# Normalised rows split into fp16 halves and turned by DMA transposes, with the queries in three fp16 products: an attention and expert kernel on one core

## The chip, the core and the metric

One core of a Trainium2 chip runs the whole kernel. Its engines are PE (TensorE, matrix products and transposes), DVE (VectorE), ACT (ScalarE), POOL (GpSimd) and SP (SyncE, which here only issues DMAs). They run their own instruction streams and wait for each other through semaphores. The metric is the device time of one execution in microseconds, as the median of several runs. All times below are microseconds unless they are marked otherwise.

## The reference

The input x is 4 x 1024 tokens of 256 features, the context 4 x 77 keys of 256. Cut to what matters:

```
def xattn(q, k, v):                     # 16 heads of 16
    qh, kh, vh = (proj(q, Wq, bq), proj(k, Wk, bk), proj(v, Wv, bv))
    scores = abs(einsum('bhsd,bhtd->bhst', qh, kh) / sqrt(16))
    out = einsum('bhst,bhtd->bhsd', softmax(scores), vh)
    return concat_heads(out) @ Wo.T + bo

def ffn(x):                             # 8 experts of 256 -> 1024 -> 256, top 2
    probs = softmax(x @ w_router)
    weights = top-2 of probs, as a mask times their values
    h = gelu(einsum('te,ieh->tih', x, w1) + b1)
    return sum over experts of weights * (einsum('tih,ihe->tie', h, w2) + b2)

x = x + tanh(g_xattn) * xattn(layernorm(x), ctx, ctx)
x = x + tanh(g_ffn)   * ffn(layernorm(x))
```

## The kernel before

The kernel has three phases. The setup (to about 20 us) loads and turns the attention weights, projects the keys and values of the context, and makes the queries of the first two pairs of tiles. The attention phase runs over 16 pairs of tiles of 128 tokens, j = 0 to 15; a pair is 256 tokens. The expert phase then takes the tokens sorted by expert, in full tiles of 256 rows and smaller ones, and is bound by PE's products.

The attention phase is written out engine by engine. Each engine has two functions, `even(j)` and `odd(j)`, that `pipeline` calls for j = -2 to 15; what stands in them works on several pairs at once, so in step j an engine may make the norm of pair j + 2, the queries of pair j + 1, the scores of pair j, the output projection of pair j - 2, the routing of pair j - 3 and the scatter of pair j - 4. The order of an engine's instructions is that of this code. `ready(engine, semaphore, j, n)` waits until a semaphore has counted the work of pair j. `exists` and `follows` say whether there is such a pair (`follows` leaves out pairs 0 and 1, which the setup serves).

The steps that the change and the prediction touch, with the lines of the profile:

- POOL, `even(j)`: `norm_factors` for the second norm of pair j - 3 (L782 var_eps, L784 neg_mean, L787 rstd) and L795 offset; L798 adds the gated bias to x_res; `norm_factors` for the first norm of pair j + 2 and L805, two instructions that write the normalised rows x_norm. `odd(j)`: `scatter_rows(j - 4)`, which makes the routed rows (L820 weighed, L822, L825) and sends them with four indirect DMAs (L833) to DRAM, to their expert's place.
- PE: `turn_normalised(j + 2)` in the odd part, four fp32 transposes of x_norm into a bank of PSUM (L1681, in a helper that turns other tiles too); in the even part the queries of pair j + 1 (L1851), eight fp32 products of 128x256 with Wq, which the names show as x_t since it lies in that tile until the experts need it.
- ACT: L945 `copy_normalised`, from the bank to xn_t in SBUF; L927 copies the queries to fp16 with their bias; L911 absolute values of the scores; L939 exponentials; L962 `normalise_row`, the second norm of a pair, which needs POOL's offset and rstd; L969 its fp16 high half in row; L950 the high half of a piece of the expert weights.
- DVE: L1144 the low half of such a piece (128x1024, with two inputs in SBUF, twice a pair); L1285 the low half of the normalised rows in row; L1183 the shares that weighed needs; L1107 and L1113 the sums of the softmax.
- SP: L714 the load of x_res for pair j - 1 in the odd part; L701 the store of x_res, L704 the load of x_in and L102 of two pieces of weights in the even part.

Of the kernel before, what the change touches and what calls it, by code (L numbers as in the profile page):

```python
# [22 lines left out]
F16 = mybir.dt.float16  # L23
# [124 lines left out]
def setup_phase(nc, t, k):  # L148

    banks = k.banks  # L150
    with ExitStack() as ctx:
# [44 lines left out]
        with nc.Block() as block:  # L196
# [27 lines left out]
            def _(act):  # L224
# [11 lines left out]
                act.wait_ge(bias_done, 1)  # L236
                act.activation(k.bias_t[:], banks[:, 2, 0:n_bias + 3 * KC], ACT.Copy).then_inc(bias_sb, 1)
                act.wait_ge(bias_sb, 1)
# [6 lines left out]
                for c in range(KC):  # L245
                    act.activation(
                        k.wq_t[:, c].rearrange("p (o r q) -> p o r q", o=KC, q=BAND),
                        banks[:, WQ, c * D:(c + 1) * D].rearrange("p (r o q) -> p o r q", o=KC, q=BAND),
                        ACT.Copy).then_inc(wq_sb, 1)
                act.wait_ge(k.xt_ps, 1)  # L250
# [14 lines left out]
                act.wait_ge(wt_done, 4)  # L265
                act.activation(k.wo_t[:].rearrange("p c o -> p (c o)"), banks[:, WO], ACT.Copy).then_inc(wo_sb, 1)
                act.wait_ge(k.xt_ps, 2)
                act.activation(xn_t[1].rearrange("p c n -> p (c n)"), banks[:, XT[1]], ACT.Copy).then_inc(k.xt_sb, 1)
# [65 lines left out]
            def _(dve):  # L334
# [56 lines left out]
                for c in range(KC):  # L391
                    dve.scalar_tensor_tensor(k.q_lo[:, 0, c], banks[:, Q0, c * PAIR:(c + 1) * PAIR],
                                             k.bias_t[:, n_bias + c:n_bias + c + 1], k.q_hi[:, 0, c],
                                             ALU.add, ALU.subtract).then_inc(k.q_lo_sb, 1)

            @block.tensor
# [111 lines left out]
def main_phase(nc, t, k, out, routed):  # L508
# [13 lines left out]
    with ExitStack() as ctx:  # L522
# [3 lines left out]
        def sem(name):  # L526
            return ctx.enter_context(nc.semaphore(name))
# [94 lines left out]
        EARLY_OPS = 15  # L622
        b2_ld = sem("b2_ld")
        row_ld, meta_ld, meta_in = k.row_ld, k.meta_ld, k.meta_in
        row_hi, row_lo = sem("row_hi"), sem("row_lo")
# [15 lines left out]
        def small_experts(eng, kept, tile, q=0, parts=1):  # L641

            if isinstance(tile, int) and LOOP_TILES.stop <= tile < FULL_TILES:
                at = (tile - LOOP_TILES.stop) * parts + q
                for small in range(FULL_TILES + at, MAX_TILES, (FULL_TILES - LOOP_TILES.stop) * parts):
                    kept[small] = expert(eng, small)

        late_meta = top[:].rearrange("p i n -> p (i n)")[:, 0:2 * SB * (E + 1)].rearrange(
# [46 lines left out]
        with nc.Block() as block:  # L695
            @block.sync
            def _(sp):
# [12 lines left out]
                def odd(j):  # L710
                    if exists(j - 1):
                        ready(sp, norm2, j - 3, 2)
                        ready(sp, x2_st[(j - 1) % 2], (j - 1) // 2 - 1, 16)
                        sp.dma_start(x_res[:, (j - 1) % 2], x_rows[j - 1]).then_inc(x_res_ld[(j - 1) % 2], 16)  # L714

                def load_tile(j, pj):
# [60 lines left out]
            def _(pool):  # L777
# [14 lines left out]
                def even(j):  # L792
# [8 lines left out]
                    if follows(j + 2):  # L801
                        norm_factors(0, stats1, factors1, norm1, j + 2)
                        ready(pool, xt_ps, j + 1)
                        for tile in range(2):
                            pool.tensor_scalar(x_norm[:, tile], x_in[:, j % 2, tile], neg_mean[:, 0, tile, 0:1],  # L805
                                               rstd[:, 0, tile, 0:1], ALU.add, ALU.mult).then_inc(norm1, 1)

                def odd(j):
                    if exists(j - 4):
                        scatter_rows(j - 4)  # L810
# [96 lines left out]
            def _(act):  # L907
# [27 lines left out]
                def exponentials(i):  # L935
                    ready(act, av_ps, i - 1)
                    for g, (first, n) in enumerate(CHUNK_GROUPS):
                        ready(act, pt_ps, i, 3, g + 1)
                        act.activation(prob_t[:, first:first + n, :].rearrange("p c n -> p (c n)"), T[:, g, 0:n * P],  # L939
                                       ACT.Exp, scale=DH ** -0.5).then_inc(pt_sb, 1)  # L940

                def copy_normalised(j):
                    ready(act, xt_ps, j)
                    ready(act, q_ps, j - 1)
                    act.activation(xn_t[:].rearrange("p c n -> p (c n)"), NORM, ACT.Copy).then_inc(xt_sb, 1)  # L945

# [149 lines left out]
            def _(dve):  # L1096
# [138 lines left out]
                def plan_early():  # L1235

                    dve.wait_ge(xt_ps, PAIRS)
                    dve.tensor_tensor(upto, k.tile_no[:, 0:RUNS].unsqueeze(2).to_broadcast([P, RUNS, RUNS]),
# [346 lines left out]
            def _(pe):  # L1585
                def score_banks_free(i):
# [12 lines left out]
                    else:  # L1599
                        ready(pe, x2t_sb, j - 3)  # L1600
                        ready(pe, x2_sb, min(j - 2, PAIRS - 1))
                        ready(pe, xt_sb, min(j + 2, PAIRS - 1))
                        ready(pe, router, j - 3, ROUTER_OPS, 1)
# [73 lines left out]
                def turn_pair(dst, src, done):  # L1677
# [5 lines left out]
                    mm.then_inc(done, 1)  # L1683

                def turn_normalised(j):
                    ready(pe, norm1, j, 2)
                    ready(pe, xt_sb, j - 1)
                    turn_pair(NORM, x_norm, xt_ps)

# [138 lines left out]
                def even(j):  # L1828
# [30 lines left out]
                def odd(j):  # L1859
# [57 lines left out]
                router_logits(PAIRS - 1)  # L1917
                pe.wait_ge(xt_sb, PAIRS)
                second_layer(0, first, 0, 0)
# [21 lines left out]
def gated_cross_attention_and_experts(nc, t, out):  # L1941
    k = Kept()
    with ExitStack() as ctx:
# [33 lines left out]
        with ExitStack() as attn_ctx:  # L1977
# [3 lines left out]

            k.wq_t = k.x_t[:, 0].bitcast(F32).rearrange("p (c n) -> p c n", c=KC)
            k.wo_t = sba("wo_t", [P, KC, D])
            k.arena = sba("arena", [P, 2 * KC * PAIR + 2 * BATCH * KC * KEYS])
# [66 lines left out]
```

## Time and profile before

| | us |
|---|---|
| median of 3 runs | 649.09 (648.47 to 650.6) |
| the profiled execution | 648.03 |
| its span, first to last instruction | 646.2 |
| PE busy | 627.9 (97%) |
| DVE busy | 454.9 (70%) |
| ACT busy | 330.7 (51%) |
| POOL busy | 309.8 (48%) |

The granted clock of TensorE was 0.995 of full speed over the span. Busy shares are means over phases with different limits: the attention phase lies between about 20 and 250 us, the experts behind it. A time in brackets behind an instruction is the idle time of its engine just before it, with what ended it.

### The profile page before, as it was taken

The numbers are of one execution on the slowest core, as the hardware profiler recorded it, in microseconds if no ns is written. First come the engines' busy times: TensorE is split into PE (matmuls) and PEld (weight loads), VectorE is DVE, ScalarE is ACT, GpSimd is POOL, SyncE is SP. The second block draws the span as 40 slices with busy tenths as digits, with TensorE's granted clock in tenths as the row PEclk, the third lists the DMA queues.
The fourth block names the chain that finished last, engine by engine and source line by source line (L and its number), as shares of the span: only waits on it lengthen the run. The fifth ranks groups of instructions, "written<-read, shape, count | busy, mean of one in ns | idle before, by whom it ended". The sixth has DMA issues, their size and how long they took to land.

```text
span 646.2 us, 20962 instructions
## 1 busy us (share of the span) xinstructions
PE 627.9 (97%) x6637; PEld 555.1 (86%) x6638; DVE 454.9 (70%) x1320; ACT 330.7 (51%) x741; POOL 309.8 (48%) x420
## 2 busy tenths in 40 slices
PE   7899999999999999999999999999999999999994
PEld 6699999999999989888888888888888888888762
DVE  4687888888888897799765646555565647777662
ACT  4668787777877785723242323333232424444431
POOL 6423477777777555776352423333242433333332
PEclk9999999999999999999999999999999999999997
DMA  6144345455554448333954333333343344433311
GB/s 207 42 137 158 117 157 158 149 173 165 168 169 137 133 136 229 89 82 68 201 75 63 51 50 49 51 51 53 50 59 53 44 58 60 53 52 40 43 19 13
DMA packets 86469, 62.43 MB, mean 97 GB/s; under 512 B 49249, under 2 KB 82087, under 8 KB 86247
## 3 DMA queue, kind: packets, MB, share of 16 engines
q1 hardware_dynamic: 73279, 43.47, 25.9%
q0 software_dynamic: 12992, 17.68, 16.5%
q8 instruction: 58, 0.95, 0.7%
q14 instruction: 36, 0.29, 0.2%
q10 hardware_dynamic: 104, 0.04, 0.0%
HBM read 28.07 MB, written 24.17 MB: 81 GB/s over the span
## 4 chain that ended last, share of the span: by engine, by line
PE 56%; DVE 1%; issue 1%; DMA 0%; POOLq 0%; DVEq 0%
PE banks L1761 20%; PE banks L1744 19%; PE banks L1794 9%; PE banks L1780 7%; DMA out_dram<-prob_t,meta 0%; POOLq L695 0%; DVE v_area L1279 0%; PE banks L1714 0%; DVE prob_t L1295 0%; DVE prob L1277 0%; DVE row L1285 0%; DVE prob L1309 0%; DVE v_area L1311 0%; PE banks L1681 0%; DVE prob_t L1299 0%
## 5 line engine op out<-in xcount | busy, mean ns | idle before, releaser
L992 ACT ACTIVATE stage<-banks,bias_t 128x256 f32<-128x256 f32 x200 | 83.8, 470 | 166.2 <-PE banks L1744 159.3
L1761 PE MATMUL banks<-w,prob 128*128 x800 | 132.4, 273 | 0.6 <-DVE v_area L1311 0.6
L1744 PE MATMUL banks<-x_t,w_hi 128*128 128x256 f16 x800 | 132.6, 273 | 0.0
L871 POOL DMA_INDIRECT out_dram<-prob_t,meta x46 | 75.8, 1647 | 99.1 <-DVE prob_t L1299 83.9
L1761 PE MATMUL banks<-w,v_area 128*128 x400 | 109.1, 273 | 0.0
L1744 PE MATMUL banks<-x_t,w_lo 128*128 128x256 f16 x400 | 109.1, 273 | 0.0
L1761 PEld LDWEIGHTS banks<-w,prob 128*128 128x128 f16 x800 | 78.1, 98 | 9.9 <-issue 0.8
L1744 PEld LDWEIGHTS banks<-x_t,w_hi 128*128 x800 | 78.1, 98 | 9.2
L1002 ACT ACTIVATE stage<-banks,bias_t 128x128 f32<-128x128 f32 (+1 forms) x168 | 49.6, 346 | 68.5 <-PE banks L1780 68.3
L833 POOL DMA_INDIRECT routed<-row,pos x64 | 70.5, 1102 | 27.9 <-issue 14.6
L1673 PEld LDWEIGHTS banks<-v_area,prob_t 128*128 128x128 f32 x640 | 74.0, 192 | 4.3 <-DVE attn L1126 0.7
L1673 PE MATMUL banks<-v_area,prob_t 128*128 128x34 f32 (+1 forms) x640 | 77.2, 277 | 0.3 <-DVE attn L1126 0.3
L1780 PEld LDWEIGHTS banks<-x_t,w_hi 128*128 x672 | 54.4, 98 | 20.7 <-issue 0.3
L1279 DVE TENSOR_TENSOR v_area<-stage,prob 128x512 f16<-128x512 f32 x100 | 69.5, 695 | 3.4
L1295 DVE SCALAR_TENSOR_TENSOR prob_t<-banks,arena 128x256 f32<-128x256 f32 x50 | 21.0, 421 | 69.8 <-PE banks L1761 68.1
L1780 PE MATMUL banks<-x_t,w_hi 128*128 128x128 f16 (+1 forms) x672 | 67.1, 211 | 0.0
L857 POOL DMA_INDIRECT out_dram<-prob_t,meta x21 | 32.1, 1531 | 68.6 <-DVE prob_t L1330 57.0
L1794 PE MATMUL banks<-w,prob 128*128 x168 | 63.2, 381 | 0.5
L1107 DVE TENSOR_REDUCE top<-prob 128x16 f32<-128x1232 f32 x32 | 45.8, 1431 | 20.8 <-ACT prob L911 20.8
L1780 PE MATMUL banks<-x_t,w_lo 128*128 128x128 f16 (+1 forms) x336 | 60.3, 210 | 0.0
L1277 DVE CAST prob<-stage 128x512 f16<-128x512 f32 x100 | 43.5, 435 | 15.5 <-ACT stage L992 13.8
L1654 PE MATMUL banks<-ident,prob 128*128 128x128 f32 x320 | 51.2, 274 | 0.1
(262 smaller groups left out, 1245.5 us busy)
## 6 DMA issues: line engine op xcount, KB each, us to landing
stage<-in_L_ffn_w_dram SPq DMA_DIRECT2D x32, 512.0 KB, 4.2
x_in<-in_x_dram SPq DMA_DIRECT2D x16, 256.0 KB, 3.9
x_res<-in_x_dram SPq DMA_DIRECT2D x16, 256.0 KB, 3.8
out_dram<-x_res SPq DMA_DIRECT2D x16, 256.0 KB, 2.8
routed<-turned SPq DMA_DIRECT2D x9, 265.0 KB
out_dram<-prob_t,meta POOLq DMA_INDIRECT x67, 3.9
routed<-row,pos POOLq DMA_INDIRECT x64, 3.3
arena<-in_L_ffn_b_dram SPq DMA_DIRECT2D x1, 1024.0 KB, 4.9
```

The costliest lines, as they stand in the source:

```text
L833: pool.indirect_dma_start(routed[:, :], bass.IndirectOffsetOnAxis(ap=pos[:, held, tile, choice:choice + 1], axis=0), row[:, held, tile], N ...
L871: pool.indirect_dma_start(out[:, :], bass.IndirectOffsetOnAxis(ap=meta_of(j, pj)[:, b, E:E + 1].bitcast(U32), axis=0), y[:, pj, b], None, ...
L992: ins = act.activation(hid[:, c], H[:, q, c % PER * SLOTS:(c % PER + 1) * SLOTS], ACT.Gelu_apprx_tanh, bias=k.bias_t[:, bass.ds(e * HC + c ...
L1002: ins = act.activation(small_part(hid_flat, q)[:, c * P:c * P + n], H[:, q, c * P:c * P + n], ACT.Gelu_apprx_tanh, bias=k.bias_t[:, bass.d ...
L1107: dve.tensor_reduce(top_part(i, 0), prob[:, i % 2, 0:SCORES].rearrange("p (h k) -> p h k", k=KEYS), AX.X, ALU.max).then_inc(top_sb, 1)
L1279: dve.tensor_tensor(h_lo[:, pj, part], hid[:, part], h_hi[:, pj, part], ALU.subtract)\
L1654: pe.matmul(T[:, g, c * P:(c + 1) * P], prob[:, i % 2, (first + c) * P:(first + c + 1) * P], k.ident[:], is_transpose=True, start=(c == 0) ...
L1673: mm = pe.matmul(V[:, first * VW:(first + n) * VW], prob_t[:, c, :], k.v_rows[:, b, c, 0:n * VW], start=(c == 0), stop=(c == PCH - 1), ski ...
L1744: mm = pe.matmul(H[:, q, c % PER * SLOTS:(c % PER + 1) * SLOTS], w[:, bass.ds(e, 1), i, c * P:(c + 1) * P].rearrange("p a n -> p (a n)"), ...
L1761: mm = pe.matmul(Y[pj][:, b * D:(b + 1) * D], h[:, pj, c, b * P:(b + 1) * P], w[:, bass.ds(e, 1), c, :].rearrange("p a n -> p (a n)"), sta ...
L1780: mm = pe.matmul(H[:, q, c % PER * P:c % PER * P + rows], w[:, bass.ds(e, 1), i, c * P:(c + 1) * P].rearrange("p a n -> p (a n)"), x[:, i] ...
L1794: mm = pe.matmul(Y[p][:, 0:width], h[p][:, c * P:(c + 1) * P], k.w2[:, bass.ds(e, 1), c].rearrange("p a i n -> p (a i n)")[:, 0:width], st ...
```

## The change

The normalised rows of pairs 2 to 15 are no longer turned by PE. ACT makes their fp16 high half and POOL the low half (the difference), both into one tile that lies where Wq lay, and SP issues two DMA transposes a pair that write the turned halves into xn_t, from SBUF to SBUF. The queries of these pairs become three fp16 products in place of an fp32 one: high half of Wq with both halves of the rows, low half of Wq with the high half. Wq and its bias are scaled by 64 ahead of the split, and the exponentials' scale is divided by 64. The halves of Wq are made at the end of the setup, by ACT and DVE. PE's transposes, ACT's copy and their waits go; POOL's x_norm waits for the low half of the pair before.

```diff
@@ sp odd(j)
+                    if follows(j + 2):
+                        ready(sp, xn_lo_sb, j)
+                        ready(sp, q_ps, j + 1)
+                        for tile in range(2):
+                            sp.dma_start_transpose(xn_halves[:, :, tile * P:(tile + 1) * P], k.xn_rows[:, tile])\
+                                .then_inc(xn_ld, 16)
@@ pool even(j), odd(j)
-                        ready(pool, xt_ps, j + 1)
+                        if j == 0:
+                            pool.wait_ge(xt_ps, 1)
+                        ready(pool, xn_lo_sb, j - 1)
...
                 def odd(j):
+                    if follows(j + 2):
+                        ready(pool, xn_hi_sb, j)
+                        pool.tensor_tensor(xn_lo, x_norm[:], xn_hi, ALU.subtract).then_inc(xn_lo_sb, 1)
                     if exists(j - 4):
                         scatter_rows(j - 4)
@@ act
-                def copy_normalised(j):
-                    ready(act, xt_ps, j)
-                    ready(act, q_ps, j - 1)
-                    act.activation(xn_t[:].rearrange("p c n -> p (c n)"), NORM, ACT.Copy).then_inc(xt_sb, 1)
+                                       ACT.Exp, scale=DH ** -0.5 / W_SCALE).then_inc(pt_sb, 1)
+
+                def high_normalised(j):
+                    if j == HEAD_PAIRS:
+                        act.wait_ge(k.wq_halves, 2)
+                        ready(act, q_ps, j - 1)
+                    ready(act, norm1, j, 2)
+                    ready(act, xn_ld, j - HEAD_PAIRS - 1, 32)
+                    act.activation(xn_hi, x_norm[:], ACT.Copy).then_inc(xn_hi_sb, 1)
@@ act odd(j)
+                    if j > 0 and follows(j + 2):
+                        high_normalised(j + 2)
                     if exists(j):
                         absolute_scores(i)
                     if j == 0:
                         copy_chunks(0)
                         copy_top(i - 1)
                         copy_chunks(3)
+                        high_normalised(j + 2)
...
-                    if exists(j + 2):
-                        copy_normalised(j + 2)
                     if token_tile(i - 1):
                         exponentials(i - 1)
@@ pe
-                        ready(pe, xt_sb, j + 1)
+                        ready(pe, xn_ld, j + 1 - HEAD_PAIRS, 32)
                         for o in range(KC):
+                            n = 0
                             for c in range(KC):
-                                mm = pe.matmul(PROJ[:, o * PAIR:(o + 1) * PAIR], k.wq_t[:, c, o * P:(o + 1) * P],
-                                               xn_t[:, c], start=(c == 0), stop=(c == KC - 1))
+                                for w, x in ((k.wq_hi, c), (k.wq_lo, c), (k.wq_hi, KC + c)):
+                                    mm = pe.matmul(PROJ[:, o * PAIR:(o + 1) * PAIR], w[:, c, o * P:(o + 1) * P],
+                                                   xn_halves[:, x], start=(n == 0), stop=(n == 3 * KC - 1))
+                                    n += 1
                         mm.then_inc(q_ps, 1)
...
-                    if exists(j + 2):
-                        turn_normalised(j + 2)
@@ setup
+                act.wait_ge(wq_sb, KC)
+                act.activation(k.wq_hi, k.wq_t[:], ACT.Copy).then_inc(k.wq_halves, 1)
...
+                dve.wait_ge(k.wq_halves, 1)
+                dve.tensor_tensor(k.wq_lo, k.wq_t[:], k.wq_hi, ALU.subtract).then_inc(k.wq_halves, 1)
```

ACT's instructions in the middle of the attention phase, from the exponentials of one tile (prob_t) to those of the next. Before:

```order
L939 ACTIVATE prob_t<-banks 128x256 [waits pt_ps]
L911 ACTIVATE prob<-banks 128x1232 [waits pt_ps,score_ps]
L950 ACTIVATE w<-stage 128x4x256 [waits stage_ld0]
L933 ACTIVATE top_t<-banks 128x128 [waits pt_ps,top_ps]
L986 ACTIVATE turned<-banks 128x512 [waits row_lo,x2t_ps]
L950 ACTIVATE w<-stage 128x4x256 [waits stage_ld1]
L945 ACTIVATE xn_t<-banks 128x512 [waits q_ps,xt_ps]
L939 ACTIVATE prob_t<-banks 128x512 [waits pt_ps,av_ps]
L939 ACTIVATE prob_t<-banks 128x512 [waits pt_ps]
L939 ACTIVATE prob_t<-banks 128x256 [waits pt_ps]
```

After, where x_t<-x_norm is the high half of the normalised rows:

```order
L961 ACTIVATE prob_t<-banks 128x256 [waits pt_ps]
L970 ACTIVATE x_t<-x_norm 128x2x256 [waits xn_ld,norm1]
L933 ACTIVATE prob<-banks 128x1232 [waits pt_ps,score_ps]
L975 ACTIVATE w<-stage 128x4x256 [waits stage_ld0]
L955 ACTIVATE top_t<-banks 128x128 [waits pt_ps,top_ps]
L1011 ACTIVATE turned<-banks 128x512 [waits row_lo,x2t_ps]
L975 ACTIVATE w<-stage 128x4x256 [waits stage_ld1]
L961 ACTIVATE prob_t<-banks 128x512 [waits pt_ps,av_ps]
L961 ACTIVATE prob_t<-banks 128x512 [waits pt_ps]
L961 ACTIVATE prob_t<-banks 128x256 [waits pt_ps]
```

The step on the normalised rows has moved from behind the second piece of weights to ahead of the absolute values, and it waits for x_norm and for the transposes of the pair before, no longer for PE.

POOL's instructions from x_norm to the offset of the second norm. Before:

```order
L805 TENSOR_SCALAR x_norm<-x_in,neg_mean,rstd 128x256 [waits xt_ps,factors1]
L805 TENSOR_SCALAR x_norm<-x_in,neg_mean,rstd 128x256
L820 TENSOR_TENSOR weighed<-mask,share 128x32 [waits shared]
L822 COPY row<-token_no 128x2
L825 TENSOR_TENSOR row<-weighed 128x2x8 [waits row_sb]
L833 DMA routed<-row,pos 35072x265 [waits places,row_lo,row_sb,row_hi]
L833 DMA routed<-row,pos 35072x265 x3
L782 TENSOR_SCALAR var_eps<-mv 128x2 [waits norm2,stats2]
L784 TENSOR_SCALAR neg_mean<-mv 128x2
L787 TENSOR_TENSOR rstd<-var_eps,minus_half 128x2 [waits factors2]
L795 TENSOR_TENSOR offset<-neg_mean,rstd 128x2 [waits factors2]
```

After, where x_t<-x_norm,x_t is the low half:

```order
L824 TENSOR_SCALAR x_norm<-x_in,neg_mean,rstd 128x256 [waits xn_lo_sb,factors1]
L824 TENSOR_SCALAR x_norm<-x_in,neg_mean,rstd 128x256
L830 TENSOR_TENSOR x_t<-x_norm,x_t 128x2x256 [waits xn_hi_sb]
L842 TENSOR_TENSOR weighed<-mask,share 128x32 [waits shared]
L844 COPY row<-token_no 128x2
L847 TENSOR_TENSOR row<-weighed 128x2x8 [waits row_sb]
L855 DMA routed<-row,pos 35072x265 [waits places,row_lo,row_sb,row_hi]
L855 DMA routed<-row,pos 35072x265 x3
L799 TENSOR_SCALAR var_eps<-mv 128x2 [waits norm2,stats2]
L801 TENSOR_SCALAR neg_mean<-mv 128x2
L804 TENSOR_TENSOR rstd<-var_eps,minus_half 128x2 [waits factors2]
L812 TENSOR_TENSOR offset<-neg_mean,rstd 128x2 [waits factors2]
```

The low half, with its wait for ACT's high half, now stands between x_norm and the scatter of routed rows, and the four indirect DMAs and the factors of the second norm stand behind it.

SP's issues of a pair. Before:

```order
L714 DMA x_res<-in_x_dram 128x2x256 [waits x2_st0,norm2]
L701 DMA out_dram<-x_res 128x2x256 [waits x2_sb]
L704 DMA x_in<-in_x_dram 128x2x256 [waits norm1]
L102 DMA stage<-in_L_ffn_w_dram 128x1024 [waits w_lo] x2
L714 DMA x_res<-in_x_dram 128x2x256 [waits x2_st1,norm2]
```

After:

```order
L725 DMA x_res<-in_x_dram 128x2x256 [waits x2_st1,norm2]
L730 DMA_TRANSPOSE xn_t<-x_t 128x4x128 [waits q_ps,xn_lo_sb]
L730 DMA_TRANSPOSE xn_t<-x_t 128x4x128
L712 DMA out_dram<-x_res 128x2x256 [waits x2_sb]
L715 DMA x_in<-in_x_dram 128x2x256 [waits norm1]
L102 DMA stage<-in_L_ffn_w_dram 128x4x256 [waits w_lo] x2
L725 DMA x_res<-in_x_dram 128x2x256 [waits x2_st0,norm2]
```

Two transposes stand behind the load of x_res and ahead of the store, and wait for the low half and for the queries of the pair before.

## Rows read from the trace of the kernel before

**Rows 1.** Busy us by engine (count), granted clock, DMA share, GB/s, in two stretches.

```profile
core 0: us, PE busy (x) PEld busy (x) DVE busy (x) ACT busy (x) POOL busy (x), PEclk, DMA share, GB/s
...
60.30:75.30 15.00, 15.00 (x173) 14.01 (x172) 12.30 (x41) 11.70 (x21) 6.59 (x13) 1.00 0.38 123
...
100.00:120.00 20.00, 20.00 (x235) 18.60 (x234) 16.39 (x58) 15.84 (x30) 15.56 (x27) 1.00 0.57 175
```

**Rows 2.** One piece of the chain that ended last: start, us, what.

```profile
271.22 2.62 PE banks L1744 x24
```

**Rows 3.** PE's timeline: start, us, line, operation, tiles, shapes, count.

```profile
32.99 1.94 PE L1851 MATMUL banks<-xn_t,x_t 128*128 128x256 f32 x8
...
103.30 1.97 PE L1851 MATMUL banks<-xn_t,x_t 128*128 128x256 f32 x8
105.11 0.60 PE L1681 MATMUL banks<-ident,attn 128*128 128x128 f32 x4
...
113.11 0.63 PE L1681 MATMUL banks<-ident,x_norm 128*128 128x128 f32 x4
113.58 0.60 PE L1654 MATMUL banks<-ident,prob 128*128 128x128 f32 x4
...
118.29 1.97 PE L1851 MATMUL banks<-xn_t,x_t 128*128 128x256 f32 x8
```

**Rows 4.** ACT's timeline, in the first pairs and in a later one.

```profile
27.06 0.64 ACT L923 ACTIVATE v_area<-banks 128x136 f32<-128x136 f32 x3
...
102.15 1.08 ACT L962 ACTIVATE turned<-x_res,offset,rstd 128x256 f32<-128x256 f32 x2
...
103.55 0.62 ACT L969 ACTIVATE row<-turned 128x512 f16<-128x512 f32 x1
105.31 0.84 ACT L927 ACTIVATE arena<-banks,bias_t 128x256 f16<-128x256 f32 x2 [1.14 <-PE banks L1851]
...
108.07 1.24 ACT L911 ACTIVATE prob<-banks 128x1232 f32<-128x1232 f32 x1
```

**Rows 5.** POOL's timeline, in an early pair and in a later one.

```profile
61.14 1.09 POOL L805 TENSOR_SCALAR x_norm<-x_in,neg_mean,rstd 128x256 f32<-128x256 f32 x2
...
104.16 2.14 POOL L805 TENSOR_SCALAR x_norm<-x_in,neg_mean,rstd 128x256 f32<-128x256 f32 x2
108.03 0.24 POOL L820 TENSOR_TENSOR weighed<-mask,share 128x32 f32<-128x32 f32 x1 [1.74 <-DVE share L1183]
...
109.40 1.11 POOL L833 DMA_INDIRECT routed<-row,pos  x1 [0.82 <-POOL row L825]
...
112.09 1.59 POOL L833 DMA_INDIRECT routed<-row,pos  x1 [0.30 <-issue]
113.98 0.96 POOL L833 DMA_INDIRECT routed<-row,pos  x1 [0.30 <-issue]
115.02 0.24 POOL L782 TENSOR_SCALAR var_eps<-mv 128x2 f32<-128x2 f32 x1
...
116.53 1.27 POOL L798 TENSOR_TENSOR x_res<-x_res,gated_bo 128x512 f32<-128x512 f32 x1
```

**Rows 6.** DVE's timeline of the same pair: the instructions with two inputs in SBUF.

```profile
104.73 1.22 DVE L1144 SCALAR_TENSOR_TENSOR w<-stage,w 128x1024 f16<-128x1024 f32 x1
...
108.88 0.66 DVE L1285 TENSOR_TENSOR row<-turned,row 128x512 f16<-128x512 f32 x1
...
111.63 1.22 DVE L1144 SCALAR_TENSOR_TENSOR w_lo<-stage,w_hi 128x1024 f16<-128x1024 f32 x1
```

**Rows 7.** Transposes by line (ns min/median/max), a DMA issue, landings in us.

```profile
L730 SPq DMA_TRANSPOSE x_t<-routed x21: 1177/1200/2017, 509.1 to 613.8; - x21
...
113.54 0.40 SPq L701 DMA_DIRECT2D out_dram<-x_res  x1
...
x_in<-in_x_dram SPq DMA_DIRECT2D x16, 256.0 KB, 3.9
...
spread_top<-spread_top SPq DMA_DIRECT2D x2, 40.0 KB, 2.1
```

More of the change, by code:

```diff
@@ L236, in _ @@
                 act.wait_ge(bias_done, 1)
-                act.activation(k.bias_t[:], banks[:, 2, 0:n_bias + 3 * KC], ACT.Copy).then_inc(bias_sb, 1)
+                act.activation(k.bias_t[:, 0:n_bias], banks[:, 2, 0:n_bias], ACT.Copy)
+                act.activation(k.bias_t[:, n_bias:n_bias + KC], banks[:, 2, n_bias:n_bias + KC], ACT.Copy, scale=W_SCALE)
+                act.activation(k.bias_t[:, n_bias + KC:n_bias + 3 * KC], banks[:, 2, n_bias + KC:n_bias + 3 * KC], ACT.Copy)\
+                    .then_inc(bias_sb, 1)
                 act.wait_ge(bias_sb, 1)
@@ L248, in _ @@
                         banks[:, WQ, c * D:(c + 1) * D].rearrange("p (r o q) -> p o r q", o=KC, q=BAND),
-                        ACT.Copy).then_inc(wq_sb, 1)
+                        ACT.Copy, scale=W_SCALE).then_inc(wq_sb, 1)
                 act.wait_ge(k.xt_ps, 1)
@@ L623, in main_phase @@
         b2_ld = sem("b2_ld")
+        xn_hi_sb, xn_lo_sb, xn_ld = sem("xn_hi_sb"), sem("xn_lo_sb"), sem("xn_ld")
         row_ld, meta_ld, meta_in = k.row_ld, k.meta_ld, k.meta_in
@@ L646, in small_experts @@
                     kept[small] = expert(eng, small)
+        xn_halves = xn_t[:].rearrange("p c n -> p (c n)").bitcast(F16).rearrange("p (c n) -> p c n", c=2 * KC)
+        xn_hi, xn_lo = k.xn_rows[:, :, 0:D], k.xn_rows[:, :, D:2 * D]
         late_meta = top[:].rearrange("p i n -> p (i n)")[:, 0:2 * SB * (E + 1)].rearrange(
@@ L939, in exponentials @@
                         act.activation(prob_t[:, first:first + n, :].rearrange("p c n -> p (c n)"), T[:, g, 0:n * P],
-                                       ACT.Exp, scale=DH ** -0.5).then_inc(pt_sb, 1)
-                def copy_normalised(j):
-                    ready(act, xt_ps, j)
-                    ready(act, q_ps, j - 1)
-                    act.activation(xn_t[:].rearrange("p c n -> p (c n)"), NORM, ACT.Copy).then_inc(xt_sb, 1)
+                                       ACT.Exp, scale=DH ** -0.5 / W_SCALE).then_inc(pt_sb, 1)
[6 more added lines that the diff above has]
+                    act.activation(xn_hi, x_norm[:], ACT.Copy).then_inc(xn_hi_sb, 1)
                 def high_half(j, half):
@@ L1235, in plan_early @@
                 def plan_early():
-                    dve.wait_ge(xt_ps, PAIRS)
+                    dve.wait_ge(xn_lo_sb, PAIRS - HEAD_PAIRS)
                     dve.tensor_tensor(upto, k.tile_no[:, 0:RUNS].unsqueeze(2).to_broadcast([P, RUNS, RUNS]),
@@ L1601, in score_banks_free @@
                         ready(pe, x2_sb, min(j - 2, PAIRS - 1))
-                        ready(pe, xt_sb, min(j + 2, PAIRS - 1))
                         ready(pe, router, j - 3, ROUTER_OPS, 1)
@@ L1683, in turn_pair @@
                     mm.then_inc(done, 1)
[L1685 to L1688, printed above, removed]
                 def turn_attention(j):
@@ L1917, in _ @@
                 router_logits(PAIRS - 1)
-                pe.wait_ge(xt_sb, PAIRS)
                 second_layer(0, first, 0, 0)
@@ L1982, in gated_cross_attention_and_experts @@
             k.wq_t = k.x_t[:, 0].bitcast(F32).rearrange("p (c n) -> p c n", c=KC)
+            k.xn_rows = k.x_t[:, 0].rearrange("p (t n) -> p t n", t=2)
+            k.wq_hi, k.wq_lo = (k.x_t[:, 1, i * KC * D:(i + 1) * KC * D].rearrange("p (c n) -> p c n", c=KC)
+                                for i in range(2))
+            k.wq_halves = attn_ctx.enter_context(nc.semaphore("wq_halves"))
             k.wo_t = sba("wo_t", [P, KC, D])
```

## The prediction

> **What bounds the kernel now.** I read the table of stretches first, to see which engine is full where. PE is busy for all of 60.30 to 75.30 and of 100 to 120; GpSimd rises from 6.59 of 15 us to 15.56 of 20 between them, since the scatters of routed rows have begun by then [rows 1]. PE's own timeline then gives the length of a pair: one group of query products begins at 103.30 and the next at 118.29, so a pair takes 14.99 us, and PE issues back to back in between [rows 3]. PE sets the pace, but the other engines are close: the timelines of ScalarE (ACT) and GpSimd (POOL) say how close. ACT waits 1.14 us for the queries in a pair [rows 4], and POOL waits 1.74 us for VectorE's (DVE's) shares [rows 5]. The expert tiles that follow start when attention has ended and are not touched; what attention gains or loses reaches the end unchanged.
>
> **What PE gains.** Each pair of queries 2 to 15, 14 in all, drops eight fp32 products, 103.30 to 105.11 = 1.81 us, and four transposes of x_norm, 113.11 to 113.58 = 0.47 us [rows 3]. It adds twelve fp16 products of 128x256. The chain has 24 of the expert's products of that shape in 2.62 us, 0.109 each [rows 2], so twelve cost 1.31. PE is left with 14.99 - 1.81 - 0.47 + 1.31 = 14.02 us a pair: 0.97 less. That is an upper bound, worth having only while PE stays the last to arrive.
>
> **What ACT and POOL pay.** ACT loses a copy out of PSUM and gains a high half of the same 128x512 elements; the nearest row from SBUF to fp16 is row<-turned, 0.62 us [rows 4]. ACT's sum hardly moves, but its place does: the copy stood behind both weight halves, with PE's transposes ahead of it, and the high half stands before the scores' absolute values, right behind the exponentials. POOL gains a subtraction of 128x512 with two inputs in SBUF; the nearest row is x_res<-x_res,gated_bo with 1.27 us, the same shape and kind but for its fp16 operands [rows 5]. It stands at the head of the odd half, before the scatter, and waits for ACT's high half. Queued behind that wait are weighed, the four indirect DMAs and the factors of the second norm, and for these factors ACT waits at normalise_row. That closes a loop through two engines which before was open at this point:
>
> ACT from normalise_row to the end of the exponentials is 102.15 to 108.07 = 5.92; less the wait of 1.14, less a gap of 0.14 between 102.15 + 1.08 and the next instruction, and less 0.1, by which an instruction follows ahead of the end that a row shows, 4.54 [rows 4]. High half: 0.52, the 0.62 less the same 0.1. Low half: 1.27. POOL from weighed to the first indirect DMA: 108.03 to 109.40 = 1.37. From there to var_eps: 109.40 to 115.02 = 5.62, in which the third DMA took 1.59 and the fourth 0.96, so 4.99 without that hold. From var_eps to the end of offset, where x_res begins: 115.02 to 116.53 = 1.51 [rows 5]. Sum: 4.54 + 0.52 + 1.27 + 1.37 + 4.99 + 1.51 = 14.20; with three handovers between engines at 0.05 (ACT began 105.31 when PE's queries ended 105.27 [rows 3, 4]) 14.35.
>
> To this come holds. The first x_norm of a pair took 2.14 - 0.55 = 1.59 us at 104.16, while DVE's low_half of 1.22 us ran beside it from 104.73; at 61.14, with no such neighbour, the two took 1.09, 0.55 each [rows 5, 6]. The third indirect DMA began at 112.09 within the low_half of 111.63 and was longer by 0.63. So a POOL instruction is held while a DVE instruction with two SBUF tensors runs. The Trainium skill, SBUF — State Buffer, section Who interferes with whom, has it as a rule: a DVE instruction with two SBUF inputs contends with a GpSimd instruction that reads SBUF, and whichever comes first holds the shared ports for its whole length; the trace agrees with its 1.59 against 0.55. By that rule the new low half is one more instruction that can block and be blocked, and it speaks against putting it on GpSimd in a full pair; the sum by the rule is the one with holds.
>
> The new low half starts when ACT's high half is done, about when DVE splits the normalised rows of the scatter (row<-turned,row, 0.66 [rows 6]), since both hang on the same stretch of ACT. I take that hold in full, 0.66 less some 0.13 of its tail, 0.53: the loop is 14.88. It would be 14.35 if the two miss each other, and 15.51 if the third DMA keeps its 0.63 as well. I leave that last one out: the loop's new place moves the DMAs by over 1 us against low_half.
>
> **DMA transposes.** SP gains two issues a pair, after the x_res load. The nearest row is the transpose that loads expert tiles, 1.200 us each [rows 7]; its data come from DRAM, these from SBUF. The landing is bounded by 2.1 us (40 KB, SBUF to SBUF) and 3.9 (256 KB from DRAM), from the issue; these carry 128 KB each. Together they take 1.20 + (2.1 to 3.9) = 3.3 to 5.1 after the low half. In a full pair the low half ends some 1.9 us behind the exponentials (108.07 + 1.9 = 110), so that the rows are there at 113.3 to 115.1, and queries are wanted at 118.29 less 0.97: hidden, with 2 to 4 us to spare. Queued behind on SP is the store at 113.54 [rows 7], then x_in and weight loads. By 110 + 2.4 = 112.4 the two are issued; cover would be gone above 1.8 us an issue.
>
> In the first pair of the new kind there is no cover. ACT's value copies end at 27.70 [rows 4]; high half, low half and the two transposes need 0.6 + 1.3 + 3.3 to 5.1 more, so 32.9 to 34.7, and PE wanted these queries at 32.99 [rows 3]. I take 0.7 late. The bias copies, wq_hi and wq_lo of the setup are half a dozen short instructions under the weight loads; I cost them at nothing, and about 1 us if that cover were not there.
>
> **Sum.** Pairs before the scatters: four at 0.97 = 3.9, less 0.7 for the first: 3.2. Then some nine pairs at 14.99 - 14.88 = 0.11: 1.0. Together 4.2. The profiled execution took 648.03 (span 646.2); 648.03 - 4.2 = 643.8. The median of the runs is 1.06 above that execution, so **645 us** as a median. A change of about 0.3% (1.95 us) is what a measurement of this kernel can tell from none.
>
> **Rivals.**
> *PE stays the bound.* If low half and DVE miss each other and the loop closes faster than my rows add up, 14.02 a pair holds for all: 3.2 + 9 x 0.97 = 11.9 us, a median near 637. For it speaks that my 14.35 is made of rows with waits in them; against it that POOL has 15.56 of 20 us busy already and gets 1.3 a pair more. 0.10.
> *Par.* The loop is 15.0 to 15.5, or the transposes land 3 us late in the first pair, and the early gain goes back: 647.1 to 651. The row at 15.51 with holds gives 3.2 - 9 x 0.52 = -1.5, 650.6. 0.18.
> *Slower: the loop falls into low_half.* The loop decides which POOL instruction meets DVE's low_half (1.22 us, twice a pair). If the first indirect DMA, or rstd and offset behind it, begin within one, each pair pays up to 1.22 - 0.13 = 1.09 on the loop. At 15.97 a pair nine pairs lose 8.8, less 3.2: 5.6, a median of 654.7; with both caught 17.06 and a median of 664. It decides from a loop of 14.99 + 3.2 / 9 = 15.35 us on, 0.47 above my sum. For it speaks that a hold of this kind stands in the pair now; against it that an engine held falls behind and so out of step with the next. One hold 0.12, both 0.10; a transpose of over 3 us an issue on SP, which would come out as high, is in these.
>
> **Chances.** Forecast 0.50 (643 to 647), PE bound 0.10, par 0.18, slower 0.22. The range takes the forecast, par, one hold, and the near part of the case with PE as bound: 640 to 657. Left out are both holds and most of the full saving, under 0.2. Faster by over 0.3%: 0.50 + 0.10 = 0.60. Within: the part of par up to 651, 0.17. Slower: 0.23.
>
> **What the profile after would show.** Right: query products begin less than 14.99 us apart, near 14.9, from the fifth pair on; the gap between the twelve products' start and the next group is 1.31; PE has idle time in 100 to 120; ACT waits for POOL at normalise_row; the low half takes 1.3 to 1.9 us; the transposes are on no chain. Wrong: a low half far from 1.27, transposes of over 1.8 us, or a full PE in that stretch. If fp16 operands make GpSimd's subtraction slower than 1.7 us, the case with holds comes in.

## The result

The changed kernel takes 652.31 us as a median (648.73 to 659.48, 26 runs) against 649.05 (26 runs): a ratio of 1.0054, 95% interval 1.0037 to 1.0071. It is slower by half a per cent; 645 had been forecast, with a faster kernel as the likely sign. The profiled execution took 651.99, its span 650.1 us (before 648.03 and 646.2).

Three rows of the page answer to the table of before: PE's and POOL's busy time, and the clock in 40 slices, each the granted share of full speed in tenths.

```profile
PE 625.2 (96%) x6637; PEld 551.7 (85%) x6638; DVE 462.1 (71%) x1321; ACT 328.6 (51%) x744; POOL 326.3 (50%) x434
...
PEclk9999998989898989999999999999999999999998
```

POOL has 16.5 us more to do; its fourteen low halves take 19.5. What was not expected is the second line: from the seventh slice to the fifteenth, of 16.25 us each, every other one is below 0.9. Over the span the granted clock is 0.983 (before 0.995). The view of stretches, with the columns of [rows 1], shows what goes ahead of a fall:

```profile
90.00:240.00 150.00, 145.21 (x1665) 134.51 (x1661) 131.93 (x429) 112.45 (x214) 113.13 (x173) 0.94 0.58 168
...
166.00:168.00 2.00, 1.27 (x25) 1.11 (x26) 2.00 (x6) 2.00 (x7) 1.89 (x3) 1.00 0.04 6
168.00:170.00 2.00, 2.00 (x38) 1.81 (x31) 1.88 (x8) 1.73 (x4) 1.25 (x3) 1.00 0.92 271
170.00:172.00 2.00, 2.00 (x14) 2.00 (x14) 1.53 (x2) 1.77 (x3) 1.74 (x4) 0.61 0.36 124
172.00:174.00 2.00, 2.00 (x7) 1.62 (x6) 1.97 (x6) 1.54 (x2) 1.13 (x2) 0.54 0.43 88
174.00:176.00 2.00, 2.00 (x19) 1.91 (x18) 1.28 (x5) 0.00 (x0) 1.70 (x2) 1.00 0.60 179
```

From 90 to 240 us PE is busy for 145.21 of 150 us, and the mean clock is 0.94; before it was 149.77 and 1.00. PE stands still for 0.7 us between 166 and 168. It then works on, at full speed, and from about 170.4 to 173.8 at half, which is the lower of its two levels, 1.2 GHz in place of 2.4. PE's timeline shows the wait and its price, with the same work in the pair behind it for comparison:

```profile
163.55 1.47 PE L1873 MATMUL banks<-xn_t,x_t 128*128 128x256 f16 x12
164.86 0.60 PE L1706 MATMUL banks<-ident,attn 128*128 128x128 f32 x4
...
167.85 0.58 PE L1638 MATMUL banks<-arena 32*128 32x154 f16 x24 [0.72 <-DVE arena L1392]
168.42 2.68 PE L1698 MATMUL banks<-v_area,prob_t 128*128 128x34 f32 x20
170.91 0.30 PE L1666 MATMUL banks<-ident_bf,top 128*128 128x128 bf16 x1
171.00 1.06 PE L1706 MATMUL banks<-ident,turned 128*128 128x128 f32 x4
171.85 2.88 PE L1720 MATMUL banks<-wo_t,turned 128*128 128x256 f32 x8
174.57 0.95 PE L1734 MATMUL banks<-w_router,turned 128*128 128x8 f32 x8
...
180.13 1.47 PE L1873 MATMUL banks<-xn_t,x_t 128*128 128x256 f16 x12
...
183.63 0.58 PE L1638 MATMUL banks<-arena 32*128 32x154 f16 x24
...
186.46 0.60 PE L1706 MATMUL banks<-ident,turned 128*128 128x128 f32 x4
186.90 1.89 PE L1720 MATMUL banks<-wo_t,turned 128*128 128x256 f32 x8
188.63 0.95 PE L1734 MATMUL banks<-w_router,turned 128*128 128x8 f32 x8
...
194.19 1.47 PE L1873 MATMUL banks<-xn_t,x_t 128*128 128x256 f16 x12
```

The pair from 180.13 to 194.19 takes 14.06 us, and the query products 1.31 (163.55 to 164.86): both are what the prediction worked out for PE. The pair from 163.55 takes 16.58, which is 2.52 more. Of this, 0.80 has passed when the scores begin (167.85 - 163.55 = 4.30, against 183.63 - 180.13 = 3.50). The rest is half clock: the four transposes take 0.85 in place of 0.44, the output projection 2.72 in place of 1.73, and the attention values ahead of them 2.49 against 2.25 (184.14 to 186.39); with what lies between them it is 1.7 us. So a wait of 0.7 to 0.8 us costs two and a half.

Pairs alternate between the two kinds: 16.60, 14.05, 16.78, 14.06, 16.58, 14.06, 16.80 and 14.08 us from 102.06 to 225.07. Who is late is read from ACT and POOL, and from DVE, in the slow pair and in the fast one:

```profile
164.09 1.09 ACT L987 ACTIVATE turned<-x_res,offset,rstd 128x256 f32<-128x256 f32 x2 [1.59 <-POOL offset L812]
...
165.77 0.82 ACT L949 ACTIVATE arena<-banks,bias_t 128x256 f16<-128x256 f32 x2
...
168.94 0.63 ACT L970 ACTIVATE x_t<-x_norm 128x512 f16<-128x512 f32 x1 [0.27 <-POOL x_norm L824]
...
176.34 1.48 ACT L961 ACTIVATE prob_t<-banks 128x512 f32<-128x512 f32 x3 [2.70 <-PE banks L1684]
...
179.10 1.09 ACT L987 ACTIVATE turned<-x_res,offset,rstd 128x256 f32<-128x256 f32 x2
```

```profile
163.87 0.19 POOL L812 TENSOR_TENSOR offset<-neg_mean,rstd 128x2 f32<-128x2 f32 x1
164.02 1.31 POOL L815 TENSOR_TENSOR x_res<-x_res,gated_bo 128x512 f32<-128x512 f32 x1
...
169.66 1.58 POOL L830 TENSOR_TENSOR x_t<-x_norm,x_t 128x512 f16<-128x512 f32 x1 [0.74 <-ACT x_t L970]
...
178.87 0.20 POOL L812 TENSOR_TENSOR offset<-neg_mean,rstd 128x2 f32<-128x2 f32 x1
...
185.16 1.16 POOL L830 TENSOR_TENSOR x_t<-x_norm,x_t 128x512 f16<-128x512 f32 x1 [1.58 <-ACT x_t L970]
...
194.94 0.23 POOL L812 TENSOR_TENSOR offset<-neg_mean,rstd 128x2 f32<-128x2 f32 x1
```

```profile
164.18 1.16 DVE L1233 TENSOR_TENSOR seen<-seen,chosen 128x8 bf16<-128x8 bf16 x1
...
166.88 0.87 DVE L1392 SCALAR_TENSOR_TENSOR arena<-banks,bias_t,arena 128x256 f16<-128x256 f32 x2
...
180.76 0.15 DVE L1233 TENSOR_TENSOR seen<-seen,chosen 128x8 bf16<-128x8 bf16 x1
```

This is, in the main, the loop that the prediction named. ACT waits 1.59 us for POOL's offset at normalise_row, its copies of the queries come late, DVE's low half of them (arena, L1392) too, and PE waits for that. DVE is late by itself too: its small addition seen took 1.16 us in place of 0.15, until POOL's x_res ended, and with little idle time from there on its low half of the queries begins 0.29 us behind the end of ACT's copies (166.59).

In the next pair ACT doesn't wait for POOL, since it is itself late behind the slow clock: it has waited 2.70 us for PE at 176.34. Its high half then keeps POOL waiting for 1.58 us, one of POOL's DMAs takes 1.54 in place of 0.97, and the offset comes 16.07 us behind the one before (178.87 to 194.94) in place of 15.00. So the fall delays the loop as well, and the pair behind this one has its wait again.

### The profile page after: what moved, and what is told of

Same layout as the page of the kernel before. It is cut to its first block, busy times and chain, and to the rows that moved or that the text cites. A ratio compares the mean times of both kernels' runs of the same rounds, so it can differ in the third digit from the quotient of the medians.

```text
span 650.1 us, 20995 instructions
## 1 busy us (share of the span) xinstructions
PE 625.2 (96%) x6637; PEld 551.7 (85%) x6638; DVE 462.1 (71%) x1321; ACT 328.6 (51%) x744; POOL 326.3 (50%) x434
## 3 DMA queue, kind: packets, MB, share of 16 engines
q0 software_dynamic: 12992, 17.68, 16.5%
## 4 chain that ended last, share of the span: by engine, by line
PE 55%; DVE 1%; issue 1%; DMA 0%; POOLq 0%; DVEq 0%
PE banks L1781 20%; PE banks L1764 19%; PE banks L1814 9%; PE banks L1800 7%; DMA out_dram<-prob_t,meta 0%; POOLq L706 0%; DVE v_area L1305 0%; PE banks L1734 0%; DVE prob_t L1321 0%; DVE prob L1303 0%; DVE row L1311 0%; DVE prob L1335 0%; DVE v_area L1337 0%; PE banks L1706 0%; DVE prob_t L1325 0%
## 5 line engine op out<-in xcount | busy, mean ns | idle before, releaser
L855 POOL DMA_INDIRECT routed<-row,pos x64 | 67.7, 1058 | 27.9 <-issue 14.6
L1698 PEld LDWEIGHTS banks<-v_area,prob_t 128*128 128x128 f32 x640 | 75.4, 195 | 5.3 <-DVE attn L1152 1.8
L1698 PE MATMUL banks<-v_area,prob_t 128*128 128x34 f32 (+1 forms) x640 | 78.9, 280 | 1.0 <-ACT prob_t L961 0.7
L961 ACT ACTIVATE prob_t<-banks 128x512 f32<-128x512 f32 (+1 forms) x96 | 45.4, 536 | 27.9 <-PE banks L1684 27.7
```

Source lines behind the costliest of these rows:

```text
L855: pool.indirect_dma_start(routed[:, :], bass.IndirectOffsetOnAxis(ap=pos[:, held, tile, choice:choice + 1], axis=0), row[:, held, tile], N ...
L1698: mm = pe.matmul(V[:, first * VW:(first + n) * VW], prob_t[:, c, :], k.v_rows[:, b, c, 0:n * VW], start=(c == 0), stop=(c == PCH - 1), ski ...
```

## The experiments

Two theories stood against each other: that the waits cost only their own length and the loop sets the mean (B), or that the fall of the clock behind them is what makes the kernel slower (A).

**Useless work on PE.**

```diff
                         for o in range(KC):
+                            for extra in range(4 if j >= 5 else 0):
+                                pe.matmul(PROJ[:, o * PAIR:(o + 1) * PAIR], k.wq_lo[:, extra % KC, o * P:(o + 1) * P],
+                                          xn_halves[:, KC + extra % KC], start=True, stop=True)
```

> The changed kernel with eight useless fp16 products of 128x256 ahead of each group of queries from the seventh pair on (their results are overwritten by the real ones), so that PE has 14.06 + 8 x 0.109 = 14.93 us of work in a pair in place of 14.06. Theory A (PE's short waits, 0.72 to 0.84 us once in two pairs, are followed by a stretch at half clock that costs 1.7 us): PE has hardly any wait left, the clock stays at full speed, pairs come at 14.96, and the kernel gets faster by work that does nothing: 645 to 648.5 us against 652.3 of the changed kernel. Theory B (the loop through ACT and POOL alone sets the mean of 15.3 us a pair, and the falls of the clock only fill its slack): 651.5 to 654 us, no faster.

Measured: 648.03 us (646.25 to 649.32, 12 runs), 0.9977 of the kernel before (0.9959 to 0.9995), 4.3 us less than the changed kernel without the useless products. The stretch has no fall:

```profile
90.00:240.00 150.00, 149.20 (x1804) 139.24 (x1802) 138.37 (x439) 115.51 (x220) 114.89 (x172) 1.00 0.59 171
```

PE has 0.87 us more to do in each pair and the kernel is faster. That can't be under B: it is the fall of the clock that costs, and work in the wait's place keeps it from falling. The loop through ACT and POOL is as long as it was: POOL's offsets come 14.89 to 14.97 us apart between 86.72 and 222.35, and 15.54 in two pairs, in which the second indirect DMA begins within DVE's low half of the weights:

```profile
156.57 1.53 POOL L855 DMA_INDIRECT routed<-row,pos  x1 [0.31 <-issue]
158.41 0.96 POOL L855 DMA_INDIRECT routed<-row,pos  x1 [0.30 <-issue]
```

```profile
156.04 1.21 DVE L1170 SCALAR_TENSOR_TENSOR w<-stage,w 128x1024 f16<-128x1024 f32 x1
```

The changed kernel has this hold in two of its nine pairs as well (1.54 us each), so it isn't what parts the two kernels.

With half as much useless work (`range(2 if j >= 5 else 0)`):

> The changed kernel with four useless products ahead of each group of queries from the seventh pair on (eight gave 648.0 us): PE has 14.5 us of work in a pair, the loop through ACT and POOL 14.96. Theory A (a wait of PE is followed by a stretch at half clock): waits of 0.4 to 0.9 us stay, fewer than in the changed kernel since PE is later; 648 to 652 us, between the two. If shorter waits are not followed by a fall, 647 to 648.5 us. Theory B would have had no effect of eight.

Measured: 648.11 us (645.05 to 650.2), 0.9985 (0.9965 to 1.0005), which lies in both of the ranges given for theory A; the waits were mostly shorter than the 0.4 to 0.9 expected. Here the pairs show the length of the loop by itself, since PE waits in each of them and the clock stays at full speed from 90 to 160 us: the scores begin at 89.38, 104.32, 119.27, 134.22 and 149.18, each behind a wait of 0.29 to 0.37 us, so 14.95 us apart:

```profile
89.38 0.58 PE L1638 MATMUL banks<-arena 32*128 32x154 f16 x24 [0.37 <-DVE arena L1392]
...
104.32 0.58 PE L1638 MATMUL banks<-arena 32*128 32x154 f16 x24 [0.29 <-DVE arena L1392]
...
119.27 0.58 PE L1638 MATMUL banks<-arena 32*128 32x154 f16 x24 [0.30 <-DVE arena L1392]
```

Falls come later, behind a wait of 0.61 at 164.58 and one of 0.28 at 226.02. So a short wait is not always followed by a fall, and no length parts those that are from those that are not.

**Less work on PE.**

```diff
+                        terms = 2 if j >= 5 else 3
...
-                                for w, x in ((k.wq_hi, c), (k.wq_lo, c), (k.wq_hi, KC + c)):
+                                for w, x in ((k.wq_hi, c), (k.wq_lo, c), (k.wq_hi, KC + c))[:terms]:
```

> The changed kernel without the product of Wq's high half with the rows' low half from the seventh pair on, which leaves that term out of the queries: PE has 14.06 - 0.44 = 13.62 us of work in a pair. Theory A: PE waits longer (1.3 us a pair if the loop is 14.96) and the falls of the clock stay or grow; the time is not below that of the changed kernel, 651 to 658 us. Theory B: the loop sets the pace, no change, 651.5 to 653. A third (PE's own work sets the pace where it is not waiting): 9 x 0.44 = 4 us faster, 648.

Measured: 651.48 us (649.23 to 652.41), 1.0033 (1.0018 to 1.0047). PE has 0.44 us less to do and nothing is gained: it waits 0.93 to 1.02 in place of 0.72 to 0.84, and pairs alternate between 16.6 or 16.7 and 13.9 or 14.0. This fits A and B alike; it excludes the third, that PE's own work sets the pace between its waits.

**The low half on DVE.** This shortens the loop and changes nothing for PE.

```diff
                 def odd(j):
-                    if follows(j + 2):
-                        ready(pool, xn_hi_sb, j)
-                        pool.tensor_tensor(xn_lo, x_norm[:], xn_hi, ALU.subtract).then_inc(xn_lo_sb, 1)
...
                         low_row(j - 3)
+                    if follows(j + 2):
+                        ready(dve, xn_hi_sb, j)
+                        dve.tensor_tensor(xn_lo, x_norm[:], xn_hi, ALU.subtract).then_inc(xn_lo_sb, 1)
```

> The changed kernel with the low half of the normalised rows made by DVE behind its low_row, in place of POOL. Theory A and the loop: without the low half's 1.2 to 1.6 us the loop through ACT and POOL is about 13.7 and PE's 14.06 sets the pace; no waits, the clock stays at full speed: 3.3 us less at the seventh pair's queries and so on, nine pairs at 14.06 in place of 15.34 = 11.5 and the fall at 232 gone = 2: 637 to 641 us. Rival (DVE is busy for over 9 of 10 us in places and becomes the bound): 645 to 650 us. Rival (transposes and not POOL are late): 651 or more.

Measured: 637.6 us (636.07 to 638.04), 0.9815 of the kernel before (0.9793 to 0.9837), faster than both. The stretch, the low half on DVE by its line (ns min/median/max), and a later group of query products:

```profile
90.00:220.00 130.00, 130.00 (x1568) 122.13 (x1568) 121.91 (x407) 106.52 (x203) 90.20 (x150) 1.00 0.68 186
```

```profile
L1439 DVE TENSOR_TENSOR x_t<-x_norm,x_t x14: 657/686/729, 27.6 to 202.6; 128x512 f16<-128x512 f32 x14
```

PE is busy for all of the 130 us, at full clock, and the groups of query products stand 14.06 us apart from 85.16 to 211.70. DVE makes the low half in 0.69 us at 94% busy (121.91 of 130) without becoming the bound: the transposes wait for it, but PE doesn't wait for them. This is the "PE stays the bound" of the prediction, at the 637 that it worked out, reached by taking the low half out of the loop.

The same with the high halves' product alone from the seventh pair on (`terms = 1 if j >= 5 else 3`):

> The kernel with the low half on DVE (637.6 us, pairs at 14.06, no wait of PE), in which from the seventh pair on the queries are the high halves' product alone (the two others are left out): PE has 13.19 us of work in a pair. Theory A: where the other engines' loop is now longer than PE's work, PE waits again and the clock falls again, with DVE in POOL's place; the time is not 8 us lower, 634 to 640 us. Theory B: pairs at the loop's length (about 13.7 without the low half), no cost of the falls: 634 us or less.

Measured: 640.87 us (639.44 to 641.54), 0.9873 (0.9847 to 0.9899), 3.3 us more than with all three products, and a little above what A gave it. PE waits 0.64 to 0.91 us in every pair. Three pairs without a fall follow each other, with the scores at 133.52, 147.48 and 161.44, so the loop without the low half is 13.96 us. Falls follow three of the waits, and the two pairs of query products with a fall in them, from 86.21 and from 158.10, take 15.64 and 15.62 us: the 1.7 of the fall stands on top of the loop. In two kernels now PE has less work and the time doesn't fall with it.

**Transposes twice.**

```diff
-                        for tile in range(2):
-                            sp.dma_start_transpose(xn_halves[:, :, tile * P:(tile + 1) * P], k.xn_rows[:, tile])\
-                                .then_inc(xn_ld, 16)
+                        for to in ([xn_twice] if j < TWICE else []) + [xn_halves]:
+                            for tile in range(2):
+                                sp.dma_start_transpose(to[:, :, tile * P:(tile + 1) * P], k.xn_rows[:, tile])\
+                                    .then_inc(xn_ld, 16)
```

The counts that PE and ACT wait for grow with it; that part of the edit isn't shown.

> The kernel with the low half on DVE, in which SP issues both transposes twice for the first ten pairs, first to a place that nothing reads; the real pair is issued 2.5 us later and lands as much later. If the transposes are hidden with 2 to 4 us to spare, as forecast: 637 to 638.5 us, at most tenths of a us a pair. If they have under 1 us to spare, each of the ten pairs loses 1.5 to 2.5 us and what the clock takes after it: 652 us or more.

Measured: 646.25 us (643.36 to 650.71), 0.9966 (0.9941 to 0.999). Neither forecast holds: 8.7 us are lost against 637.6, in the main behind four waits of PE for the rows, of which these are three:

```profile
35.36 2.72 PE L1880 MATMUL banks<-xn_t,x_t 128*128 128x256 f16 x12 [1.66 <-DMA xn_t<-x_t]
...
49.96 0.71 PE L1880 MATMUL banks<-xn_t,x_t 128*128 128x256 f16 x5 [1.01 <-DMA xn_t<-x_t]
...
150.31 1.00 PE L1880 MATMUL banks<-xn_t,x_t 128*128 128x256 f16 x5 [0.57 <-DMA xn_t<-x_t]
```

The first two pairs have no cover for 2.5 us, and half clock from 34.6 to 41.4 comes with it. In the later ones PE waits twice only, 0.31 us at 105.75 and 0.57 at 150.31, so the cover there is about what the second pair of transposes takes, at the low end of the 2 to 4 us forecast, in this kernel with DVE's low half. Each of these two waits is followed by a fall, and their pairs take 15.74 us: 1.7 above 14.06, again. The rows of a later pair also land later behind their issue: PE went on at 150.31, 3.2 us behind the end of the last issue at 147.12, while in the first pair it was 1.3 us, here (35.36 behind 34.01) as in the changed kernel (34.98 behind 33.64). That isn't due to the doubling, and what it is due to was not found.

**Two small ones.** The low half of Wq at the start of the attention phase:

```diff
-                dve.wait_ge(k.wq_halves, 1)
-                dve.tensor_tensor(k.wq_lo, k.wq_t[:], k.wq_hi, ALU.subtract).then_inc(k.wq_halves, 1)
...
+                dve.wait_ge(k.wq_halves, 1)
+                dve.tensor_tensor(k.wq_lo, k.wq_t[:], k.wq_hi, ALU.subtract).then_inc(k.wq_halves, 1)
                 low_values()
                 pipeline(even, odd)
```

> The changed kernel with the low half of Wq made at the start of DVE's attention phase in place of the end of the setup. If the subtraction with its two inputs in SBUF held POOL's last affine_select of spread_top (1.68 us against 1.24 before), this is 1.24 again, PE's wait at the end of the setup falls from 1.20 to 0.6 to 0.8, and the kernel is 0.4 us faster, less than can be told from the time. If the select's 1.68 had another cause it stays.

Measured: 652.72 us (649.22 to 654.67), 1.0053 (1.0031 to 1.0076). The select takes 1.24 us, PE waits 0.32 at the end of the setup; but both numbers are the same in the kernel with eight useless products, where Wq's low half stands where it was. So the 1.68 us of the changed kernel's profile belong to that execution, and the setup's added work costs nothing that shows here. The kernel is otherwise the changed one, and its trace repeats the pattern: five falls, and pairs of 14.05 and 16.6 to 17.0 us.

Eight useless products in the first pair, on the kernel with DVE's low half, for the fall at 27 to 31 us that this kernel has and the kernel before has not:

```diff
+                    if j == 0:
+                        pe.wait_ge(k.wq_halves, 2)
+                        for extra in range(8):
+                            pe.matmul(NORM[:, 0:PAIR], k.wq_hi[:, 0, 0:P], k.wq_hi[:, 0], start=True, stop=True)
                     if token_tile(i - 1):
                         turn_probs(i - 1)
```

> The kernel with the low half on DVE, and eight useless products where the transposes of x_norm stood in the first pair: there PE now waits 0.70 us for DVE's values behind a wait of 1.20, and the clock was at half from 27 to 31 us. Theory A: the second wait is filled, no fall at 27 to 31, the first queries come up to 1 us earlier unless the transposes hold them: 636 to 637.5 us, against 637.6. If the fall comes all the same, the first wait of 1.20 is enough for it: no change.

Measured: 636.47 us (635.07 to 638.52), 0.9804 (0.9783 to 0.9826). The range overlaps with that of the kernel without them (636.07 to 638.04), and while the fall at 27 to 31 is gone, a wait of 0.82 us has come at 30.69 and a longer fall behind it, from 32 to 39. Inconclusive.

## Why the prediction was wrong

**PE's saving: right.** 14.06 us a pair were measured where PE doesn't wait (14.02 forecast), 1.31 for the twelve products.

**The loop: right in size, in place only in part.** 14.88 was forecast; 14.95 us were measured, as the distance of the scores while PE waits in each pair (four useless products), and 106.37 - 91.41 = 14.96 in the changed kernel itself. The sum led from the offset through ACT, from normalise_row to the exponentials. That stretch took 4.58 us (164.09 to 168.67, with 4.54 forecast), but behind it ACT waits 0.27 more for POOL's x_norm at 168.94. What closes the loop there is POOL's own work of x_res, the factors of the first norm and x_norm; that it is so near to ACT's is luck. The low half took 1.42 us as a median, 1.16 to 1.73, against 1.27 and a hold of 0.53. The hold was of the kind described, and the rule of the Trainium skill (SBUF — State Buffer, section Who interferes with whom), that whichever comes first has the shared ports, is seen from both sides: at 169.66, 0.10 behind the start of DVE's row<-turned,row, POOL's low half took 1.58; at 185.16, 0.37 ahead of it, it took 1.16 and DVE's instruction 1.34 in place of 0.66. Without the low half the loop is 13.96.

The hold of a DMA, 0.63, was left out of the sum, as the loop's new place would move the DMAs away from low_half. It stood in two of nine pairs, at the second DMA, and made the loop 15.54 where nothing else was late (eight useless products); the prediction had 15.51 for that case. The prediction also read 1.59 us for the first x_norm at 104.16; by the trace it is the second one, which began at 104.71, together with DVE's low half (104.73) and not 0.57 us ahead of it.

**The step that failed: "nine pairs at 14.99 - 14.88".** It took a pair as long as the longer of loop and PE, so that a wait of PE would cost its own length and no more. From 87.00 to 225.07 nine pairs took 138.07 us, 15.34 each: 3.1 us more than before (134.98, from 88.31 to 223.29) where 1.0 less was forecast. With a loop of 14.95 and PE at 14.06, PE gets ahead, waits 0.7 to 0.8 us, and then loses 1.7 at half clock; the pair behind runs at 14.06. Two such pairs take 30.7 us, two at the loop's length 29.9. That the clock is what costs was shown by the useless products, which take the falls away and 4.3 us with them: their nine pairs took 135.80 us (86.20 to 222.00), 15.09 each. So of the 4.2 us between the forecast of 133.9 (9 x 14.88) and 138.07, 2.3 go with the falls. The other 1.9 are the loop's, 1.2 of them by the hold that was left out (2 x 0.59); with no fall the nine pairs still take 0.8 us more than before, where 1.0 less was forecast. The Trainium skill, TensorE: Matmul & The Clock Gate, section A second HAM failure mode: psum-queue depth-cycling, tells of a kernel in which short idle gaps between groups of products make the clock go back and forth; the trace agrees, with 5 falls behind 0.72 to 0.83 us each. It would have been a rival of the forecast, and it was not among those given; "PE has idle time in 100 to 120" stood there as a sign that the forecast is right, and it was the sign of its loss.

**The first pairs: the term was 3.2; here 1.3, elsewhere 0.2 to 3.3.** The queries of the seventh pair came at 87.00 against 88.31 before. In this execution the first new queries came 2.0 us later than before (34.98 against 32.99), since the setup ended 1.5 us later (scores at 22.25 against 20.73) and the transposes landed 0.3 us late. In the other kernels that share these pairs, the seventh pair's group of products came 0.2 us earlier than before (less work on PE, where half clock lasted from 28.0 to 38.3), 2.1 (eight useless products), 3.0 (low half of Wq later) and 3.3 (four useless products). Counted from the first scores, four of these five executions gain 2.5 to 2.8 us. So the size was nearly right, and one execution may miss it by 2 to 3 us.

**Behind the last queries** nothing had been forecast, and 2.1 us were lost (650.1 - 225.07 against 646.2 - 223.29): the last wait, 0.83 us at 229.47, has its fall from 231.9 to 235.3.

**The transposes: right.** 1.26 us an issue as a median (1.20 forecast), and PE waited 0.3 us for them, in the first pair.

**The rivals.** "The loop falls into low_half" had the right sign; its cause occurred in part, as the first DMA was held in no pair and the second in two of nine. "Par", 647.1 to 651, came near the 652.3, and one of its reasons is there: without falls the loop has a mean of 15.09, in its 15.0 to 15.5. The falls, which make up the rest, are in neither.

## What to carry to other kernels

When PE's work is cut below the length of a loop through other engines, its waits become short and frequent, and what each costs at half clock can exceed all that was cut: read the granted clock behind a wait, not the wait alone. Then either shorten the loop first (here the low half, 1.42 us as a median on POOL, moved to DVE, where it takes 0.69 and PE doesn't come to wait for it: +0.5% turned into -1.8%), or leave PE the work that fills the wait.

## What was not expected of the hardware

A fall was seen behind waits of 0.28 to 1.02 us in a stretch in which PE was otherwise full: 2.4 to 3.1 us after the wait's end where PE waited for DVE's low half of the queries (wait to 106.37, half clock from 109.0 to 112.4), and 0.3 and 0.5 us after it where it waited for doubled transposes. Each of these lasted 3.4 us at half clock, which is 1.7 us of work. Waits as long were without one: 0.84 at 91.41 in the changed kernel, 0.64 and 0.65 in the kernel with one product, and 1.20 at 26.24 in the kernel before. What parts them was not found. Over the changed kernel's runs the time follows the clock roughly: executions with a mean of 0.983 took 649.6 to 652.0 us, those with 0.972 took 655.4 to 656.8, but 0.980 goes with 650.3 to 654.6. That the number of falls sets this spread is likely and not shown, as one execution was traced.

That a DVE instruction with two inputs in SBUF can be held by POOL shows even in a tiny one: seen, 128x8, took 1.02 to 1.18 us in place of 0.15 in four pairs of the changed kernel (102.69, 133.91, 164.18 and 195.40), each time until POOL's x_res ended, and in no pair of the kernel before. Each of the four pairs has a wait of PE and a fall; two other waits, at 91.41 and 229.47, came without it.
